# A vision-transformer layer on eight cores: row maxima, shift and scores in two query chunks, in one order for both images

### Which function is being tuned?

```python
q, k, v = heads(h @ wq.T), heads(h @ wk.T), heads(h @ wv.T)   # 4 query heads, 2 key/value heads, 16 features
q, k = rotary(q), rotary(k)
scores = q @ k.T / sqrt(16)                                   # 784 x 784 a head
scores = where(causal, scores, -1e30)
att = softmax(scores, axis=-1)
x = x + merge(att @ v) @ wo.T
probs = softmax(rmsnorm(x) @ router_w.T)                      # 8 experts, the best 2 are kept
out = x + sum(weight[e] * ((silu(f @ w1[e].T) * (f @ w3[e].T)) @ w2[e].T) for e in range(8))
```

### What was edited?

The maxima of an image now have an early part (16 fills, query tiles 0 to 3) and a late part (24 fills). The first half of the shift runs after the early part, the second after the late part. The 11 pieces of the scores are reordered: four pieces of queries 0 to 447 first, then seven of the rest. One string, `ATTENTION_TURN`, replaces three: x and y are the maxima of images 0 and 1, u and t their shifts, s and z their scores, p and q the preparation, d the residual, a, r and w image 0's `after`, `route` and `spread`. Early fills of image 0 use four banks, all others two; the shift always uses banks 6 and 7. `pv` exists per image and is saved per chunk, the exponentials alternate between two buffers by piece, and two query/key tiles move into space used earlier by other tiles. Image 1's value projection is issued one step later, and the residual's normalisation waits for another signal.

```diff
         h2, x2 = each("h2", rows), each("x2", rows)
         qx = each("qx", [Q_ROWS, NH, TOK], F32R)
-        pv = sb("pv", [128, TOK])
+        pv = each("pv", [128, TOK])
         yn = sb("yn", [128, TOK])
...
         rs_a, rs_ln = both("rs_a"), both("rs_ln")
         qkh, qkl = [[early(f"{n}_{i}", [QK, TOK], F32R) for i in range(OWN)] for n in ("qkh", "qkl")]
-        qk = early_each("qk", [QK, TOK])
-        qk_sin = [yn[0:QK, :], pv[0:QK, :]]
+        qk = [silu_1[0:QK, :], silu_2[0:QK, :]]
+        qk_sin = [yn[0:QK, :], pv[1][0:QK, :]]
         early_room.close()
...
         def second_pass(recall, memory, prepare, residual, maxima, shift, scores, after, route, spread, experts, finish):
-            in_turn(MEMORY_TURN, o=recall(), m=memory(), p=prepare(0), q=prepare(1), d=residual(), x=maxima(0))
-            in_turn(SCORE_TURN, u=shift(0), s=scores(0), x=maxima(1), t=shift(1))
-            in_turn(SCORE_TURN2, s=scores(1), a=after(0), r=route(0), w=spread(0))
+            in_turn(ATTENTION_TURN, o=recall(), m=memory(), p=prepare(0), q=prepare(1), d=residual(), x=maxima(0), u=shift(0),
+                    s=scores(0), y=maxima(1), t=shift(1), z=scores(1), a=after(0), r=route(0), w=spread(0))
             in_turn(EXPERT_TURN, e=experts(0), a=after(1), r=route(1), v=spread(1))
...
         SP = [{name: sem(f"{name}_{i}") for name in in_prepare} for i in range(OWN)]
-        RING = [[0, 1, 2, 3], [4, 5]]
+        def fill_bank(i, f):
+            return f % 4 if not i and f < EARLY_FILLS else 4 + f % 2
         AFTER_BANK = [4, 0]
...
         OWN_FROM = 4
         OWN_BANK = [4 + (OWN_FROM + 2 + i) % 4 for i in range(OWN)]
-        SHIFT_BANK = [6, 4]
+        SHIFT_BANK = 6
         SPREAD_BANK = [4, 0]
...
                 pool.wait_ge(S["qx_zero"], OWN)
-                pool.wait_ge(S["smax_read"], 1)
+                pool.wait_ge(SP[1]["qkl_ready"], 2)
                 for c in range(2):
...
                             pool.wait_ge(S["exp_done"], i * 22 + 2 * n + hp + 1)
-                            d = pt[0:TP, kb % 2, 2 * hp:2 * hp + 2, kb * TP:(kb + 1) * TP]
+                            d = pt[0:TP, (11 * i + n) % 2, 2 * hp:2 * hp + 2, kb * TP:(kb + 1) * TP]
                             nc.gpsimd.affine_select(out=d, in_=d, compare_op=ALU.is_ge, fill=0.0, base=0,
...
                 b = 4 * i
                 S = SP[i]
-                if not i:
+                if i:
+                    yield
+                else:
                     pe.wait_ge(weights_split, len(SPLIT))
...
                 last.then_inc(S["qk_ps"], 1)
                 yield
-                yield
+                if not i:
+                    yield
                 yield
...
                 pe.wait_ge(S["qx_zero"], OWN)
-                if i:
-                    for c in range(2):
-                        pe.wait_ge(SP[1][f"rows{c}_ready"], 3)
                 pe.wait_ge(S["masks_ready"], 1)
                 pe.wait_ge(SP[i]["rows0_ready"], 3)
                 pe.wait_ge(SP[i]["rows1_ready"], 3)
-                ring, f = RING[i], 0
+                f = 0
                 for qt in range(NT):
...
                         for k0, k1 in key_chunks(qt):
-                            if f >= len(ring):
-                                pe.wait_ge(S["smax_read"], FILLS * i + f + 1 - len(ring))
+                            if not i and f < EARLY_FILLS:
+                                if f >= 4:
+                                    pe.wait_ge(S["smax_read"], f - 3)
+                            elif not i and f < EARLY_FILLS + 2:
+                                for c in range(2):
+                                    pe.wait_ge(SP[1][f"rows{c}_ready"], 3)
+                            else:
+                                pe.wait_ge(S["smax_read"], FILLS * i + f - 1)
                             wide = max(k1 - k0, LEAST)
                             diag = max(k0, qt * TP)
-                            o = ring[f % len(ring)] * BANK - k0
+                            o = fill_bank(i, f) * BANK - k0
                             last = mm(flat[0:TP, o + k0:o + k0 + wide], qx[i][:, h, qt * TP:(qt + 1) * TP],
...
             def shift(i):
-                pe.wait_ge(S["max_ready"], i + 1)
-                if not i:
-                    pe.wait_ge(S["rest_saved"], 2 * OWN)
                 for c, (t0, t1) in enumerate(CHUNKS):
+                    if c == 0:
+                        pe.wait_ge(S["smax_read"], FILLS * i + EARLY_FILLS)
+                    else:
+                        pe.wait_ge(S["max_ready"], i + 1)
+                    if i:
+                        pe.wait_ge(S["pv_saved"], c + 1)
+                    else:
+                        pe.wait_ge(S["rest_saved"], 2 * OWN)
                     for t in range(t0, t1):
-                        last = mm(P[64:96, SHIFT_BANK[i] + c, (t - t0) * TP:(t - t0 + 1) * TP], mx[i][:, t, :],
+                        last = mm(P[64:96, SHIFT_BANK + c, (t - t0) * TP:(t - t0 + 1) * TP], mx[i][:, t, :],
                                   ident[0:TP, 0:TP], start=True, stop=True)
                     last.then_inc(S["mxt_ps"], 1)
-                yield
+                    yield
             def scores(i):
-                if i:
-                    pe.wait_ge(S["exp_done"], 22)
...
                     kb, q0, q1 = PIECES[n]
                     for hp in range(2):
-                        m = 2 * n + hp
+                        m = 22 * i + 2 * n + hp
                         if n == 0:
                             pe.wait_ge(S["mrow_act"], 4 * i + 2 * hp + 2)
+                        if n == EARLY_PIECES:
                             pe.wait_ge(S["mrow_dve"], 4 * i + 2 * hp + 2)
                         if m >= 2:
-                            pe.wait_ge(S["exp_done"], 22 * i + m - 1)
+                            pe.wait_ge(S["exp_done"], m - 1)
                         for j in range(2):
...
                     if q0 == kb * TP:
                         pe.wait_ge(S["diag_done"], 14 * i + 2 * kb + 2)
-                    c = q0 >= 448
+                    c = n >= EARLY_PIECES
                     for h in range(NH):
                         last = mm(P[32 * h:32 * h + 32, 6 + c, q0 - 448 * c:q1 - 448 * c], v1[i][:, kb, h // 2, :],
-                                  pt[0:TP, kb % 2, h, q0:q1], start=(kb == 0), stop=(kb == (6 if c else 3)))
+                                  pt[0:TP, (11 * i + n) % 2, h, q0:q1], start=(kb == 0), stop=(kb == (6 if c else 3)))
                     last.then_inc(S["pv_ps"], 1)
...
                 yield
-                if i:
-                    pe.wait_ge(S["pv_saved"], 2)
                 for n in range(1, len(PIECES) + 1):
...
                 b = AFTER_BANK[i]
                 if not i:
-                    pe.wait_ge(S["mrow_act"], 4 * OWN)
-                    pe.wait_ge(S["mrow_dve"], 4 * OWN)
+                    pe.wait_ge(S["smax_read"], FILLS * OWN)
                 pe.wait_ge(S["pv_saved"], 2 * i + 2)
                 for c in range(2):
-                    mm(P[:, DEN_BANK[i] + c, 0:width(c)], con[:, C_DEN:C_DEN + 128], pv[:, tok_cols(c)], start=True,
+                    mm(P[:, DEN_BANK[i] + c, 0:width(c)], con[:, C_DEN:C_DEN + 128], pv[i][:, tok_cols(c)], start=True,
                        stop=True).then_inc(S["den_ps"], 1)
...
                 act.wait_ge(S["mxt_ps"], 2 * i + 1)
                 for h in range(NH):
-                    nc.scalar.activation(qx[i][64:96, h, tok_cols(0)], P[64:96, SHIFT_BANK[i], 0:width(0)], ACT.Copy,
+                    nc.scalar.activation(qx[i][64:96, h, tok_cols(0)], P[64:96, SHIFT_BANK, 0:width(0)], ACT.Copy,
                                          scale=con[64:96, C_MAXROW + h:C_MAXROW + h + 1]
                                          ).then_inc(S["mrow_act"], 1)
                 yield
+                yield
             def scores(i):
+                def saved(c, pieces):
+                    act.wait_ge(S["pv_ps"], 11 * i + pieces)
+                    copy(pv[i][:, tok_cols(c)], P[:, 6 + c, 0:width(c)]).then_inc(S["pv_saved"], 1)
...
                         yield
-                    if kb >= 2:
-                        act.wait_ge(S["pv_ps"], 11 * i + first_piece(kb - 1))
+                    if 11 * i + n >= 2:
+                        act.wait_ge(S["pv_ps"], 11 * i + n - 1)
                     for hp in range(2):
-                        m = 2 * n + hp
-                        act.wait_ge(S["st_ps"], 22 * i + m + 1)
+                        m = 22 * i + 2 * n + hp
+                        act.wait_ge(S["st_ps"], m + 1)
                         b = (m % 2) * 2
-                        nc.scalar.activation(pt[0:TP, kb % 2, 2 * hp:2 * hp + 2, q0:q1],
+                        nc.scalar.activation(pt[0:TP, (11 * i + n) % 2, 2 * hp:2 * hp + 2, q0:q1],
                                              P[0:TP, b:b + 2, unread:unread + q1 - q0], ACT.Exp,
```

(31 more changed lines are left out.)

### Where does the old version spend its time?

One profiled execution on the slowest core, in us unless ns is written; L12 is line 12 of the kernel. 1 busy time (PEld: TensorE's weight loads), 2 busy tenths in 40 slices (PEclk: granted clock), 3 DMA queues, 4 the chain that ended last, 5 costly groups with the idle time before them and its releaser, 6 DMA issues.

```text
span 343.2 us, 8984 instructions; the slowest of 8 cores (339.6 to 343.2 us)
## 1 busy us (share of the span) xinstructions
PE 294.3 (86%) x3828; PEld 181.7 (53%) x3828; DVE 215.3 (63%) x449; ACT 188.4 (55%) x361; POOL 43.7 (13%) x66
## 2 busy tenths in 40 slices
PE   2987679999989996776899699969887997999996
PEld 1241246676666765223776456645445654566563
DVE  2246757888888875457589627754556667645552
ACT  1599758776677752265353234558566473534441
POOL 8001100000000000320020001112320311211211
PEclk9999889999999999698559659999999998999999
DMA  7997000000000000000000000000000000010000
GB/s 177 316 241 160 1 3 4 4 4 4 6 2 5 6 3 4 0 2 0 1 0 2 0 0 2 0 2 0 1 3 1 2 0 0 2 23 0 1 15 11
DMA packets 4376, 8.63 MB, mean 25 GB/s; under 512 B 2512, under 2 KB 3152, under 8 KB 4208
## 3 DMA queue, kind: packets, MB, share of 16 engines
q1 hardware_dynamic: 4336, 8.05, 9.3%
HBM read 7.65 MB, written 0.40 MB: 23 GB/s over the span
## 4 chain that ended last, share of the span: by engine, by line
PE 64%; DVE 18%; ACT 9%; issue 5%; DMA 2%; POOL 1%; SPq 0%; DVEq 0%; ACTq 0%
PE P L1134 10%; PE P L777 7%; PE P L721 6%; PE P L996 5%; PE P L764 5%; PE P L715 4%; PE P L1156 4%; PE P L1159 4%; PE P L1038 3%; DVE mx L1732 3%; PE P L1051 3%; DVE dz_rows L1591 3%; DMA x1f<-in_patches 2%; DVE dsum L1554 2%; PE P L700 2%
## 5 line engine op out<-in xcount | busy, mean ns | idle before, releaser
L1458 ACT ACTIVATE su<-P 128x448 f32<-128x448 f32 (+3 forms) x48 | 23.8, 497 | 37.0 <-PE P L1134 34.7
L1732 DVE TENSOR_REDUCE mx<-P 112x1 f32<-112x336 f32 (+5 forms) x80 | 34.5, 480 | 12.4 <-PE P L999 8.3
L1134 PE MATMUL P<-xm,wmh 128*128 128x448 f32 (+3 forms) x96 | 35.8, 376 | 3.6 <-ACT su L1458 1.8
L1405 ACT ACTIVATE pt<-P 112x672 f32<-112x672 f32 (+3 forms) x44 | 26.0, 642 | 20.6 <-PE P L1038 20.2
L1845 DVE TENSOR_TENSOR hh<-su,P 128x448 f32<-128x448 f32 (+3 forms) x48 | 26.4, 561 | 11.7 <-ACT su L1458 10.7
L1134 PE MATMUL P<-xm,wml 128*128 128x448 f32 (+3 forms) x96 | 32.7, 343 | 0.0
L996 PE MATMUL P<-kx,qx 128*112 128x336 f32 (+4 forms) x80 | 30.2, 437 | 2.8 <-DVE mx L1732 1.4
L1212 ACT ACTIVATE si<-P,fraw 128x512 f32<-128x512 f32 (+1 forms) x26 | 17.4, 669 | 21.8 <-PE P L715 21.8
L777 PEld LDWEIGHTS P<-dz_rows,xs_rows 64*64 64x64 f32 x784 | 21.3, 133 | 10.4 <-DVE dz_rows L1591 10.4
L1134 PEld LDWEIGHTS P<-xm,wmh 128*128 128x128 f32 (+1 forms) x96 | 17.7, 185 | 16.4 <-issue 9.8
L777 PE MATMUL P<-dz_rows,xs_rows 64*64 64x128 f32 x784 | 24.4, 272 | 1.0 <-DVE dz_rows L1591 1.0
(11 more groups left out here) (234 smaller groups left out, 652.2 us busy)
## 6 DMA issues: line engine op xcount, KB each, us to landing
x1f<-in_patches SPq DMA_DIRECT2D x2, 768.0 KB, 11.3
mraw<-in_w SPq DMA_DIRECT2D x2, 724.0 KB, 17.8
x1f<-in_patches SPq DMA_DIRECT2D x1, 832.0 KB, 13.4
con<-in_con SPq DMA_DIRECT2D x1, 823.0 KB, 15.8
rope<-in_rope SPq DMA_DIRECT2D x1, 588.0 KB, 15.8
x1f<-in_patches SPq DMA_DIRECT2D x1, 512.0 KB, 8.4
own<-in_own SPq DMA_DIRECT2D x1, 392.0 KB, 9.6
w<-in_w SPq DMA_DIRECT2D x1, 384.0 KB, 18.3
```

The source lines that it names most:

```text
L1134: last = mm(P[0:m, b + n % 2, 0:width(c)], w[:, o:o + m], xm[j][:, tok_cols(c)], start=(w is wmh), stop=(w is wml))
L1405: nc.scalar.activation(pt[0:TP, kb % 2, 2 * hp:2 * hp + 2, q0:q1], P[0:TP, b:b + 2, unread:unread + q1 - q0], ACT.Exp, scale=float(HD) ** ...
L1458: nc.scalar.activation(su[0:r, n % 2, 0:w], P[0:r, 2 + n % 2, 0:w], ACT.Silu).then_inc(S["silu_done"], 1)
L1732: V.reduce_max(part, flat[0:TP, o:o + k1 - k0], axis=AX.X).then_inc(S["smax_read"], 1)
```

### How fast was the old version?

| what | value |
|---|---|
| time, median of 3 runs | 346.39 us (343.72 to 346.91) |
| the profiled execution's own time | 344.89 us |
| its span, slowest of 8 cores (339.6 to 343.2) | 343.2 us |
| busy: PE, VectorE, ScalarE, GpSimd | 294.3, 215.3, 188.4, 43.7 us |
| row maxima, 80 reductions on VectorE | 34.5 us, 480 ns each |
| maxima products on TensorE, 80 | 30.2 us, 437 ns each |
| exponentials on ScalarE, 44 | 26.0 us, 642 ns each |
| TensorE busy in 186 to 192, 192 to 198, 228 to 234 us | 4.60, 4.27, 3.44 of 6 us |
| share of the chain that ended last: PE, VectorE, ScalarE | 64%, 18%, 9% |

### Did it help?

Change in run time: +3.3%.

The changed kernel takes 358.57 us, the kernel before 346.25 us. The ratio is 1.0331, 95% interval 1.0276 to 1.0387: slower by 3.3%, some 12 us. Times are medians of all runs of a kernel; ratios count only undisturbed ones (355.59 to 359.16 us here) and leave out runs in which cores ran markedly longer at a lower clock (378.51 us here).

What follows compares the result with a forecast made beforehand. TensorE was taken to set the pace, with the normalisation and routing chain (18 to 19 us) binding after image 0's denominator. Nothing net before it, 3 to 5 us gained behind: 346.4 - 4.4 = 342.0 us, range 335.5 to 348.0.

Steps and rivals of the forecast that it cites:

- so scores fill the VectorE-bound stretch of both images: In both images' maxima: scores of the first 448 queries start after 16 fills and occupy TensorE while VectorE sets the speed.
- unlikely side: At the first shift and routing: TensorE's waits halve the clock, each reduction stalls the ring, 350 us; slower by over 1%: 0.16.
- Image 0's denominator comes about when it came: From the first maximum to image 0's denominator: savings and costs about cancel, so it still comes at 233 us.
- 9.2 us won back (waits and half clock): From first maximum to image 0's denominator: TensorE regains 5.7 us of idle time and 3.5 us of half clock.
- 4.7 us of scores moved ahead: Before image 0's denominator: seven steps of image 1's scores, four of weights and three of values, add 4.7 us.
- 4 to 6 us of new handovers: At the four half shifts: waits for residual copies or the last maximum open 4 to 6 us of new holes.
- The gain lies behind it: After image 0's denominator: fewer score pieces beside normalisation and routing, and last values saved earlier (2 us); together 3 to 5 us.

### Why was the prediction wrong?

The main cause: with two PSUM banks and three fills of maxima between two steps of scores, TensorE, which fills a bank, and VectorE, which reduces it, take turns instead of overlapping. With the late fills on three banks and nothing else different, the changed kernel falls from 358.6 to 349.35 us (ratio to the kernel before 1.007 instead of 1.033), which is 9.2 of the 12.3 us lost. Each image has a late stretch, in which its last 24 fills alternate with scores; the two fall from 18.4 and 18.9 us (means of eight cores) to 14.6 and 14.2 us.

- **The step that failed: "so scores fill the VectorE-bound stretch of both images".** The prediction summed the work per engine, and let the two-bank ring (the banks that the fills go round) stall only on its unlikely side, after a fall of the clock. But TensorE can be at most two fills ahead of VectorE. While it does a step of scores, VectorE empties both banks and stands idle; then, of three fills in a row, the third must wait for a whole reduction (0.46 to 0.58 us). The kernel before has the same two banks for image 1 but two fills a step, where the chain shows TensorE alone, and its image 0 had four banks for all 40 fills, which the change took away for the 24 late ones. At full clock alone the turn-taking costs 2.8 us a late stretch: on a core with a granted clock of 1.00 in both, they took 16.9 and 17.0 us; with three banks, at the same clock, 14.1 and 14.2 us.

- **The clock was named, but as the unlikely side.** The prediction's strongest way to the other side was a fall to half clock, after which the two-bank ring stalls on each reduction, at 350 us. Both came, but the ring stalls at full clock too, and together they cost more. On two of the eight cores image 1's late stretch ran at a granted clock of 0.5 (1.2 GHz) for nearly all of its length and took 23.6 us, on four 17.0 us; the time is that of the slowest core, so two cores suffice. With a product that nobody reads in each of these waits, all eight cores stay at 1.00 in that stretch and take 18.2 us. In image 0's late stretch the same products did not hold the clock (0.91 to 0.92 on six cores); why it falls there is open. The kernel then takes 355.2 us, a gain that is not clear of noise. The Trainium skill, "TensorE: Matmul & The Clock Gate", section "A second HAM failure mode: psum-queue depth-cycling", tells of a kernel with bf16 operands that cycles through PSUM banks: TensorE is idle for short times between groups of products, often enough that its clock swings between the two levels. The trace agrees as far as the fall goes: 0.50 from 222 to 240 us on the slowest core, where no wait of its products between 200 and 240 us is longer than 0.9 us; but there the clock stayed low instead of swinging.

- **"Image 0's denominator comes about when it came" holds once the ring has three banks.** The prediction set 9.2 us won back (waits and half clock) against 4.7 us of scores moved ahead and 4 to 6 us of new handovers, that is, of waits at the half shifts, where the maxima pass from VectorE through TensorE to the engine that copies them. From the first product that projects queries and keys to image 0's first logarithm the kernel before takes 77.4 us, the change 87.0, the change with three banks 77.9. But the terms offset by luck: the value projection of image 1, moved one step later, lets the first fill come 4.1 us earlier (11.7 instead of 15.8 us after that first product), which the prediction did not count, and the handovers cost more than the 4 to 6 us it gave them: with three banks, TensorE's waits around the four half shifts add up to some 8 us on the slowest core (2.0 us for ScalarE's copies ahead of the first, 1.8 us behind VectorE's copies of image 0). In the kernel after, the chain at the first runs over ScalarE from 173.7 to 176.9 us:

```profile
173.73 0.54 ACT kx L1199
...
175.30 0.45 ACT kx L1199
...
175.77 1.11 ACT x L1199 x4
...
177.02 0.93 PE P L1025 x8
```

(Slowest core; line 1025 is the first half of the shift, which waits 2.0 us for the last of ScalarE's copies out of banks 6 and 7.)

- **"The gain lies behind it" was wrong in sign.** Between the logarithms of the two images, 3 to 5 us less was forecast, because fewer scores stand there and image 1's denominator no longer waits for its last values. The stretch went from 23.6 to 24.8 us, and to 25.1 with three banks. TensorE, with less to do beside the chain of normalisation and routing, ran part of it at half clock: the mean granted clock there was 1.00 on seven of eight cores before, 0.70 to 0.78 after the change and with three banks. With three banks and products that nobody reads in three of the later waits it took 23.4 us, and 22.2 us on the one core whose clock stayed at 1.00. So even at full clock the step is worth 1.3 us by that core (23.5 us before), not 3 to 5: the scores that were moved ahead had cost little where they stood.

- **What stays open:** the last 2 to 3 us (ratio 1.0067 with three banks). The longer stretch between the logarithms accounts for 1.5 us of it in the profiled executions and the first stretch for 0.5 us; filling the later waits moved the loss to a later place instead of removing it.

### What carries over to other kernels?

When a producer and a consumer share a ring of buffers and other work stands in the producer's order between its fills, count the fills between two pieces of that other work against the buffers: two buffers served two fills a step here, three fills wanted a third. Summing each engine's busy time does not show this; a chain that alternates between the two engines does. On eight cores judge by the slowest: with many short waits on TensorE the same stretch kept its clock on four cores here and lost half of it on two.

### What did the runs show of the hardware?

With two banks the same program's late stretch took 17.0, 18.0 or 23.6 us by core, with three banks 14.2 us on every one. Products that are never read, put into waits of some 0.4 us, kept the granted clock at 1.00 on all eight cores in that stretch, where without them four fell below it; in image 0's late stretch they did not, on six cores. In the runs that the ratios count, the slowest core then took 352.6 to 354.1 us instead of 353.9 to 357.5, but the median core 351.4 to 351.8 instead of 349.0 to 350.3. Where eighteen such products were put behind three banks, the stretch beside them gained 1.7 us and the one after it lost 1.8.
